# Software pipelining the last layer norm of an attention and expert block, with fewer tiles put aside

## The edit

Seven tiles are put aside instead of nine, at other steps of the loop; the three held tiles are 7, 8 and 9, two of them computed before the hidden layer; so tiles 10 to 15 compute their base product in the last stage, alternating with put-aside tiles. In the last stage VectorE adds the put-aside sum of tile s before it forms the shift of tile s - 1, and ScalarE applies tile s - 1 before Ln and Exp of tile s. In the loop the moments are taken at other steps, and the last half added in the loop moves behind the loss.

```diff
--- before.py
+++ after.py
@@ -46,15 +46,15 @@
 NSTEP = S_X2T + 31
 
 
-NST = 9
-
-HELD = (9, 11, 10)
-
-LAST = [9, 11, 10, 0, 1, 12, 2, 3, 13, 4, 5, 14, 6, 7, 15, 8]
+NST = 7
+
+HELD = (7, 8, 9)
+
+LAST = [7, 8, 9, 0, 10, 1, 11, 2, 12, 3, 13, 4, 14, 5, 15, 6]
 
 PART = (3, 7, 11, 14, 15)
 
-BSTEP = [32, 34, 36, 38, 40, 42, 44, 46, 48, 50, 52, 53]
+BSTEP = [33, 37, 42, 44, 45, 47, 49, 50, 52, 53]
 
 
 def build_program():
@@ -150,8 +150,7 @@
         bb = w3.bitcast(F32)[64:65, W3_BB:W3_BB + 1024]
 
         zf = [w2.bitcast(F32)[:, i * 1024:(i + 1) * 1024] for i in range(4)]
-        zf += [w4.bitcast(F32)[:, i * 1024:(i + 1) * 1024] for i in range(4)]
-        zf += [ekr.bitcast(F32)[:, i * 1024:(i + 1) * 1024] for i in range(NST - 8)]
+        zf += [w4.bitcast(F32)[:, i * 1024:(i + 1) * 1024] for i in range(NST - 4)]
 
         wc = ekr[:, 8192:16384]
 
@@ -496,6 +495,10 @@
                     t.matmul(pb[3][:, 0:512], w0(c), qt(n), start=True, stop=False)
                     t.matmul(pb[3][:, 0:512], w3[0:32, c * 128:c * 128 + 128], shf(ltb),
                              start=False, stop=True).then_inc(st_mm, 1)
+                if g == NSTEP - 1:
+
+                    t.wait_ge(mx_rd, 32)
+                    base_aside(5, 0, pb[2])
                 if g >= S_X2T and (g - S_X2T) % 2 == 0:
                     lt = (g - S_X2T) // 2
                     t.wait_ge(x2_ap, lt + 1)
@@ -509,20 +512,19 @@
                     mm.then_inc(x2t_mm, 1)
 
 
-            t.wait_ge(mx_rd, 32)
             t.wait_ge(eq_ex, 32)
-            base_aside(6, 0, pb[2])
-            base_aside(6, 1, pb[3])
+            base_aside(5, 1, pb[3])
             t.wait_ge(den_ln, 32)
-            base_aside(7, 0, pb[4])
+            base_aside(6, 0, pb[4])
             t.wait_ge(res_ad, 32)
             t.wait_ge(l_ch, 4)
             t.matmul(pb[6][:, 0:8], onesf_s[:], lsum[:, 0:8], start=True,
                      stop=True).then_inc(loss_mm, 1)
-            base_aside(7, 1, pb[5])
-            t.wait_ge(st_ad, 14)
-            base_aside(8, 0, pb[2])
-            base_aside(8, 1, pb[3])
+            base_aside(6, 1, pb[5])
+            for i, n_st in ((0, 10), (1, 12)):
+                t.wait_ge(st_ad, n_st)
+                for oh in range(2):
+                    base(HELD[i], oh, pb[2 * i + oh], False)
             t.wait_ge(d_wd, 16)
             t.wait_ge(e_ch, 2)
             t.wait_ge(x2t_ev, 16)
@@ -535,10 +537,9 @@
                                   xt[:, ltb * 4096 + kc * 512:ltb * 4096 + kc * 512 + 512],
                                   start=(kc == 0), stop=(kc == C - 1))
                 mm.then_inc(h_mm, 1)
-            for i, n_st in ((0, 12), (2, 16), (1, 18)):
-                t.wait_ge(st_ad, n_st)
-                for oh in range(2):
-                    base(HELD[i], oh, pb[2 * i + oh], False)
+            t.wait_ge(st_ad, 14)
+            for oh in range(2):
+                base(HELD[2], oh, pb[4 + oh], False)
 
             t.wait_ge(d_wu, 16)
             t.wait_ge(h_ev, 4)
@@ -653,22 +654,27 @@
                          bias=0.0, scale=1.0)
             a.activation(w3[0:64, W3_MSEL + 512:W3_MSEL + 1024], pb[7][0:64, 0:512],
                          AF.Identity, bias=0.0, scale=1.0).then_inc(m_ev, 1)
-            for i, lt in enumerate(LAST):
-                ls = lns(i)
-                a.wait_ge(agb, i + 1)
-                a.activation(ls[:, 14:15], ls[:, 13:14], AF.Ln, bias=epscol[:],
-                             scale=1.0).then_inc(lnb, 1)
-                a.wait_ge(lnb, i + 1)
-                a.activation(ls[:, 15:16], ls[:, 14:15], AF.Exp, bias=0.0,
-                             scale=-0.5).then_inc(rsb, 1)
-                a.wait_ge(nmb, i + 1)
-                if i >= 3:
-                    a.wait_ge(d_out[i % 3], 16 * (i // 3))
-                for oh in range(2):
-                    x = a.activation(zst[i % 3][:, oh * 512:oh * 512 + 512],
-                                     pb[2 * (i % 4) + oh][:, 0:512], AF.Identity,
-                                     bias=ls[:, 16:17], scale=ls[:, 15:16])
-                x.then_inc(o_ap, 1)
+
+            for s in range(LT + 1):
+                if s >= 1:
+                    i = s - 1
+                    ls = lns(i)
+                    a.wait_ge(nmb, i + 1)
+                    if i >= 3:
+                        a.wait_ge(d_out[i % 3], 16 * (i // 3))
+                    for oh in range(2):
+                        x = a.activation(zst[i % 3][:, oh * 512:oh * 512 + 512],
+                                         pb[2 * (i % 4) + oh][:, 0:512], AF.Identity,
+                                         bias=ls[:, 16:17], scale=ls[:, 15:16])
+                    x.then_inc(o_ap, 1)
+                if s < LT:
+                    ls = lns(s)
+                    a.wait_ge(agb, s + 1)
+                    a.activation(ls[:, 14:15], ls[:, 13:14], AF.Ln, bias=epscol[:],
+                                 scale=1.0).then_inc(lnb, 1)
+                    a.wait_ge(lnb, s + 1)
+                    a.activation(ls[:, 15:16], ls[:, 14:15], AF.Exp, bias=0.0,
+                                 scale=-0.5).then_inc(rsb, 1)
 
         @blk.vector
         def _(v):
@@ -818,7 +824,7 @@
                         pbb[7][:].rearrange("p (c l) -> p c l", c=C)).then_inc(x2t_ev, 1)
                     if lt in PART:
                         pending.extend((c, PART.index(lt)) for c in range(C))
-                n = len(pending) if g == NSTEP - 1 else 4 if g >= NSTEP - 3 else 1
+                n = len(pending) if g >= NSTEP - 2 else 1
                 for c, q in pending[:n]:
                     lo = PART[q - 1] + 1 if q else 0
                     b = (lo // 4) * 4096 + c * 512 + (lo % 4) * 128
@@ -826,7 +832,7 @@
                     v.bn_stats(mstat[:, c * 30 + q * 6:c * 30 + q * 6 + 6],
                                xt[:, b:b + (PART[q] + 1 - lo) * 128]).then_inc(mst_bn, 1)
                 del pending[:n]
-                if g - 1 in BSTEP:
+                if g - 1 in BSTEP and g < NSTEP - 1:
                     half_aside(BSTEP.index(g - 1), BSTEP.index(g - 1) % 2)
 
 
@@ -850,8 +856,8 @@
                             ALU.add).then_inc(l_ch, 1)
             v.wait_ge(l_ch, 3)
             v.tensor_add(lsum[:, 0:8], lsum[:, 0:8], lsum[:, 8:16]).then_inc(l_ch, 1)
-            half_aside(12, 2)
-            half_aside(13, 3)
+            half_aside(9, 1)
+            half_aside(10, 2)
             v.wait_ge(loss_mm, 1)
             v.tensor_reduce(pick[:, 0:1], pb[6][:, 0:8], AX.X, ALU.min).then_inc(e_ch, 1)
             v.wait_ge(e_ch, 1)
@@ -872,7 +878,7 @@
                          pick[0:64, 0:8]).then_inc(v_bd, 1)
             v.wait_ge(v_bd, 2)
             v.tensor_reduce(bdcol[:], pick[0:64, 8:16], AX.X, ALU.add).then_inc(v_bd, 1)
-            for i, b in ((14, 4), (15, 5), (16, 2), (17, 3)):
+            for i, b in ((11, 3), (12, 4), (13, 5)):
                 half_aside(i, b)
 
             v.wait_ge(d_cb, 16)
@@ -885,25 +891,33 @@
             v.tensor_add(w3[64:65, W3_MSEL + 512:W3_MSEL + 1024], pb[7][64:65, 0:512],
                          bb[:, 512:1024]).then_inc(mb_ad, 1)
             z_done = 0
-            for i, lt in enumerate(LAST):
-                ls = lns(i)
-                b0 = pb[2 * (i % 4)]
-                b1 = pb[2 * (i % 4) + 1]
-                v.wait_ge(out_mm, i + 1)
-                if lt < NST:
-                    v.tensor_add(b0[:, 0:512], b0[:, 0:512], zf[lt][:, 0:512])
-                    v.tensor_add(b1[:, 0:512], b1[:, 0:512], zf[lt][:, 512:1024]).then_inc(z_ad, 1)
-                    z_done += 1
-                    v.wait_ge(z_ad, z_done)
-                if i >= 4:
-                    v.wait_ge(o_ap, i - 3)
-                v.bn_stats(ls[:, 0:6], b0[:, 0:512])
-                v.bn_stats(ls[:, 6:12], b1[:, 0:512]).then_inc(bnb, 1)
-                v.wait_ge(bnb, i + 1)
-                v.bn_aggr(ls[:, 12:14], ls[:, 0:12]).then_inc(agb, 1)
-                v.wait_ge(rsb, i + 1)
-                v.scalar_tensor_tensor(ls[:, 16:17], ls[:, 12:13], -1.0, ls[:, 15:16],
-                                       ALU.mult, ALU.mult).then_inc(nmb, 1)
+            for s in range(LT + 1):
+                if s < LT:
+                    lt = LAST[s]
+                    b0 = pb[2 * (s % 4)]
+                    b1 = pb[2 * (s % 4) + 1]
+                    v.wait_ge(out_mm, s + 1)
+                    if lt < NST:
+                        v.tensor_add(b0[:, 0:512], b0[:, 0:512], zf[lt][:, 0:512])
+                        v.tensor_add(b1[:, 0:512], b1[:, 0:512],
+                                     zf[lt][:, 512:1024]).then_inc(z_ad, 1)
+                        z_done += 1
+                if s >= 1:
+                    i = s - 1
+                    ls = lns(i)
+                    v.wait_ge(rsb, i + 1)
+                    v.scalar_tensor_tensor(ls[:, 16:17], ls[:, 12:13], -1.0, ls[:, 15:16],
```

(11 more changed lines are left out.)

## What the kernel has to compute

```python
def _layernorm(x, axis=-1, eps=1e-5):
    m = jnp.mean(x, axis=axis, keepdims=True)
    v = jnp.var(x, axis=axis, keepdims=True)
    return (x - m) / jnp.sqrt(v + eps)

def _L0_ffn_ref(x, base_W, base_b, disc_mu, disc_sigma, down_W, down_b, up_W, up_b, conv_W, conv_b):
    ...
    base = jnp.einsum('btd,od->bto', x, base_W) + base_b
    m1 = x.mean(axis=1)
    m2 = (x * x).mean(axis=1)
    inv_var = 1.0 / (disc_sigma * disc_sigma)
    losses = (jnp.einsum('bd,ed->eb', m2, inv_var) - 2.0 * jnp.einsum('bd,ed->eb', m1, disc_mu * inv_var)
              + jnp.sum(disc_mu * disc_mu * inv_var, axis=1)[:, None]) / D
    idx = jnp.argmin(losses, axis=0)
    Wd, bd = (down_W[idx], down_b[idx])
    Wu, bu = (up_W[idx], up_b[idx])
    Wc, bc = (conv_W[idx], conv_b[idx])
    h = jax.nn.relu(jnp.einsum('btd,bdr->btr', x, Wd) + bd[:, None, :])
    a = jnp.einsum('btr,brd->btd', h, Wu) + bu[:, None, :]
    y = jnp.einsum('btd,bod->bto', a, Wc) + bc[:, None, :]
    return base + y

x = L0_attn_x                      # (8, 2048, 1024)
x = _layernorm(x + _L0_attn_ref(x, Wq, bq, Wk, bk, Wv, bv, Wo, bo, Wrf))
x = _layernorm(x + _L0_ffn_ref(x, base_W, ...))
```

## The kernel as it stood

| | us |
|---|---|
| median of 3 runs (lowest, highest) | 447.03 (446.56, 449.76) |
| the profiled execution, its own time | 447.7 |
| its span on the slowest core (3) | 446.2 |
| spans of the eight cores | 441.7 to 446.2 |
| TensorE busy (matmul) | 387.9 (87%) |
| VectorE busy | 231.0 (52%) |
| ScalarE busy | 194.3 (44%) |
| GpSimd busy | 61.5 (14%) |
| chain that ended last: TensorE, VectorE, issue, DMA, ScalarE | 71%, 13%, 6%, 4%, 3% |

### Profiler output for the unedited kernel

The page is one execution under the profiler, slowest core; times in us unless marked ns, Lnnn a source line. Parts: engine busy times, 40 slices in busy tenths (PEclk is TensorE's granted clock), DMA queues, the critical chain, the costliest instruction groups (busy, mean ns, idle before and its releaser), DMA issues.

```text
span 446.2 us, 6671 instructions; the slowest of 8 cores (441.7 to 446.2 us)
## 1 busy us (share of the span) xinstructions
PE 387.9 (87%) x2117; PEld 182.5 (41%) x2117; DVE 231.0 (52%) x461; ACT 194.3 (44%) x351; POOL 61.5 (14%) x72
## 2 busy tenths in 40 slices
PE   0599999989999989999999999999888789866670
PEld 0155555535444455544444444444343334322220
DVE  0046777740100284323455567777888840377664
ACT  1045555521111143387575666676432101165554
POOL 8400000000000020033332232333100050000000
PEclk9999999989999999999999999999999699988866
DMA  7999999999800000000000000000000049033433
GB/s 92 164 166 172 155 168 183 168 166 174 143 1 1 1 6 2 1 0 1 1 1 1 0 1 1 1 1 1 1 0 2 0 62 172 3 142 154 165 154 142
DMA packets 9427, 30.92 MB, mean 69 GB/s; under 512 B 1425, under 2 KB 2065, under 8 KB 8498
## 3 DMA queue, kind: packets, MB, share of 16 engines
q0 software_dynamic: 6368, 21.90, 30.9%
q1 hardware_dynamic: 3026, 8.61, 4.9%
HBM read 44.01 MB, written 8.39 MB: 117 GB/s over the span
## 4 chain that ended last, share of the span: by engine, by line
PE 71%; DVE 13%; issue 6%; DMA 4%; ACT 3%; POOL 1%; DVEq 1%; ACTq 0%; POOLq 0%
PE pb L349 13%; PE pb L430 13%; PE pb L321 13%; PE pb L454 11%; PE pb L409 6%; DMA w<-wk 3%; DVE lnst L900 3%; PE pb L497 2%; DVE lnst L901 2%; PE pb L506 2%; PE pb L485 2%; PE pb L335 2%; PE pb L442 2%; PE pb L337 2%; PE pb L533 2%
## 5 line engine op out<-in xcount | busy, mean ns | idle before, releaser
L321 PE MATMUL pb<-xt,w 128*128 128x512 bf16 x256 | 65.1, 398 | 16.0 <-DMA xt<-xT 14.3
L409 PE MATMUL pb<-w,xt 128*128 128x512 bf16 x256 | 68.2, 422 | 12.3 <-ACT yt L668 12.0
L454 PE MATMUL pb<-gt,ekr 128*128 128x512 bf16 x256 | 60.5, 379 | 3.0 <-DVE yt L783 3.0
L430 PE MATMUL pb<-xt,w 128*128 128x512 bf16 x256 | 60.5, 380 | 0.0
L349 PE MATMUL pb<-ekr,xr 128*128 128x512 bf16 x256 | 57.6, 387 | 0.9 <-ACT ekr L588 0.9
L953 POOL TENSOR_TENSOR ekr<-ekr,kring 128x512 bf16<-128x512 bf16 x32 | 36.9, 1152 | 111.0 <-ACT kring L627 111.0
L409 PEld LDWEIGHTS pb<-w,xt 128*128 128x128 bf16 x256 | 26.6, 106 | 49.4 <-issue 25.7
L583 ACT ACTIVATE kring<-pb,smallsb 128x512 bf16<-128x512 f32 x32 | 22.0, 687 | 51.7 <-PE pb L321 51.7
L321 PEld LDWEIGHTS pb<-xt,w 128*128 128x128 bf16 x256 | 24.0, 100 | 43.0 <-issue 22.2
L797 DVE TENSOR_REDUCE mx<-pb 128x8 f32<-128x512 f32 x32 | 22.0, 688 | 37.6 <-PE pb L442 37.6
L349 PEld LDWEIGHTS pb<-ekr,xr 128*128 128x128 bf16 x256 | 25.4, 100 | 31.7 <-issue 3.3
(11 more groups left out here) (139 smaller groups left out, 464.2 us busy)
## 6 DMA issues: line engine op xcount, KB each, us to landing
out<-yt SPq DMA_DIRECT2D x16, 512.0 KB, 2.7
xr<-xtok POOLq DMA_DIRECT2D x4, 1024.0 KB, 53.8
xt<-xT POOLq DMA_DIRECT2D x3, 1024.0 KB, 32.8
w<-wk POOLq DMA_DIRECT2D x8, 256.0 KB, 17.7
w<-wv POOLq DMA_DIRECT2D x1, 2048.0 KB, 74.9
w<-wo POOLq DMA_DIRECT2D x1, 2048.0 KB, 86.3
w<-wq POOLq DMA_DIRECT2D x1, 2048.0 KB, 97.8
w<-wbase POOLq DMA_DIRECT2D x1, 2048.0 KB, 31.0
```

What stands on the lines that cost most here:

```text
L321: mm = t.matmul(pb[i % 2][:, 0:512], w1[:, c * 1024 + kc * 128:c * 1024 + kc * 128 + 128], xt[:, ltb * 4096 + kc * 512:ltb * 4096 + kc * 5 ...
L409: mm = t.matmul(bank[:, 0:512], x2t(lt, kc), w1[:, wb:wb + 512], start=(kc == 0), stop=(alone and kc == C - 1))
L430: mm = t.matmul(pb[n % 2][:, 0:512], w2[:, wb:wb + 128], xt[:, xb:xb + 512], start=(kc == 0), stop=(kc == C - 1))
L454: mm = t.matmul(pb[5 + half][:, 0:512], phi((lt // 4) * 8 + c)[:, (lt % 4) * 128: (lt % 4) * 128 + 128], gt[:, c * 1024 + half * 512:c * 1 ...
```

## A guess before measuring

The prediction took the last stage to be bound by VectorE's order of work, within the last 100 us. Gains of 9 + 3.5 + 3 = 15.5 us from 447.0 gave 431.5 us, range 426 to 438.

## Measured

Run time went down by 3.2%.

| | before | after |
|---|---|---|
| median, us | 447.66 | 433.89 |
| ratio after to before (95% interval) | | 0.9682 (0.9634 to 0.9731) |
| span of the profiled execution, slowest core, us | 446.2 | 431.4 |
| spans of the eight cores, us | 441.7 to 446.2 | 429.3 to 431.4 |

Both medians are of 4 runs, one more than in the table ahead for the kernel before. One of the four runs of the kernel after took 495.0 us, with the cores of one die at a granted clock of 0.81 to 0.84 instead of 0.97, and the ratio leaves it out. The kernel became 3.2% faster, 14.2 us by the ratio; 15.5 were forecast. The table gives where the gain arises: the start of an instruction that marks a point of the program, as the median over the eight cores of the profiled execution (a single core lies up to 3 us off, as the cores of the kernel before do not run level).

What follows compares the result with a forecast made beforehand.

Steps and rivals of the forecast that it cites:

- 9 us in the last stage: Last stage: the next tile's adds fill VectorE's 0.8 us idle time before the shift; 53.6 to 44.6 us.
- The feared outcome: Last stage: six base products at TensorE's lower clock make it some 65 us, kernel about 452 us; slower given 0.02.
- The mis-sized term: Between choice of expert and last stage: two held tiles move ahead, freeing up to 7 us; conv weights limit it to 3.5.
- The third term: Ahead of the choice of expert: moments and one half tile less give about 2 us, the loop perhaps 1; 3 together.

## Afterwards

### Why the prediction was right, and where a term was off

The forecast was 431.5 us (426 to 438); the kernel takes 433.9, before 447.7. Its sum had three terms: 9 us in the last stage, 3.5 us between the index of the expert and that stage, and 3 us ahead of the index.

**The main cause: the order of VectorE's work in the last stage.** Before, VectorE finished one tile before it touched the next: add, statistics, aggregate, then 0.8 us of waiting for ScalarE, then the shift. With the next tile's adds in that wait, the stage fell from 53.55 to 43.6 us. With this order alone put into the kernel before, nine tiles still put aside, the kernel took 439.7 us against 448.0 and the stage 44.3 us; with the old order put back into the kernel after, it took 441.4 us against 433.9 and the stage 50.8. So the order carries some 8 of the 14 us. The forecast said 44.6 us for the stage, from 3.15 us for a tile with adds and 2.5 without. The trace has 2.81 and 2.66, so that a pair of tiles, one of each kind, fell from 6.53 to 5.47 us, by 1.06 us. The forecast had counted only the 0.8 us of idle time before the shift; the adds start 0.13 us after the aggregate does and so use nearly all of the 1.0 us from the aggregate to the shift, and the shift overlaps the end of the second add. The smaller number of put-aside tiles had little to do with it: 0.7 us in the new order.

**The feared outcome did not come.** Six base products instead of four in the last stage could have made TensorE the limit, if its clock had stayed at the lower level. On the slowest core it did begin low, after 2.9 us of idle time, and then rose; up to 393.4 us the chain of waits goes over TensorE there. Windows of the kernel after (matmul, weight load, VectorE, ScalarE, GpSimd busy; granted clock; DMA):

```profile
381.00:387.00 6.00, 5.66 (x13) 1.75 (x13) 3.17 (x8) 1.95 (x4) 0.00 (x0) 0.50 0.00 0
...
400.00:410.00 10.00, 8.77 (x40) 3.67 (x39) 7.91 (x18) 7.25 (x16) 0.00 (x0) 1.00 0.41 165
```

From 400 us on the clock is whole, with 8.8 of 10 us busy; before the change the same window had 6.6 us at 0.83. On the other cores the first window had a clock of 0.69 to 0.95. (The forecast put the clock of this stage before the change at 0.7 to 0.83; windows of that trace give 0.76 to 0.87.) TensorE has four bank pairs to run ahead in, and VectorE waited for it 1.1 us ahead of one shift and 1.8 us ahead of the first statistics, no more. So the forecast was right to expect more work with fewer gaps.

**The mis-sized term: between the index of the expert and the last stage.** 3.5 us were forecast from moving two held tiles (32 matmuls, 7 us) ahead of the hidden layer, 1.7 came: from the index to the sums of the product of up and conv weights with the biases it is 24.4 us instead of 26.1 (times behind the index are medians of each core's own difference). The forecast took those 7 us as free until the conv weights land, and stopped there. Two things were left out.

The larger is TensorE's queue ahead of the hidden layer. Four half tiles moved in and only two put-aside halves went: 40 base matmuls stand there instead of 24, and the hidden layer starts 9.85 us behind the index instead of 4.95. The 40 begin at the lower clock after 4.5 us without work, and take 10.1 to 11.7 us instead of 8.8. The change moved that pause to where it costs: before, TensorE idled for 4.3 us ahead of the last transposes, and the 24 base matmuls behind them took 7.4 us on the slowest core while VectorE still worked on the loss; after, the transposes and 16 base matmuls are done earlier, and the pause stands ahead of the loss. So the last matmul of the product starts 23.55 us behind the index instead of 25.55.

The other is the row of the conv bias. It is gathered behind the conv weights, landed 14.4 us after its issue, and is then added on one partition in 1.2 us, and the sums wait for that. Before, this addition was ready 23.0 us behind the index, 3.1 us before the sums; after, it is ready at 24.3 us, and the sums follow at 24.4. Without the conv bias the sums came at 23.85 us, 0.55 us sooner, and no more, as TensorE was next. So of the 1.8 us that are missing, some 1.25 go to TensorE's queue and 0.55 to the bias.

That the conv weights allowed what the forecast said, a further run shows: kept busy by 20 unused matmuls in the pause, TensorE reached the hidden layer about 3 us earlier and then waited for the conv weights, and the product's last matmul started 21.75 us behind the index, 3.8 us sooner than before the change. But the sums still waited for the bias and came at 23.7 us, and the kernel took 434.2 us, no less. Two limits lie within a microsecond: taking away either one gives 0.55 to 0.7 us at the sums and little or nothing at the end. Taking away both was not tried. Still the move is needed: with all held tiles behind the hidden layer the kernel took 437.2 us.

**The third term was right in sum and wrong in its parts.** 3 us were forecast ahead of the index, 2.8 came. About 2 of them were to come from moments no longer in front of the last shift and one half tile less, perhaps 1 from the loop. The loop gave 2.0 us by its last residual add. The moments gave 0.45 us at the index: the last shift came 1.5 us earlier against the last add, but the same moments then stood in front of the last copy of the transposes, which used to wait for TensorE. With the moments put back the kernel took 434.2 us against 433.9. The loop's 2.0 us were not tried by a run of their own, but the traces account for them: from the first to the last residual add TensorE, on the slowest core, was busy for 121.7 of 124.7 us before, and after for 118.2 of 122.7, with 72 base matmuls instead of 88. The two halves fewer save 3.5 us of work, and 1.5 us more of waiting at the new steps take a part of it back.

### What to carry to other kernels

Where an engine waits for another inside each tile, put the next tile's independent work into that wait: expect about the smaller of wait and work as the gain. Here 1.2 us of adds went into the 1.0 us between aggregate and shift, and a pair of tiles became 1.06 us shorter. Work taken from in front of one step of an engine that works in order lands in front of another; ask what that next step was waiting for, and count only the slack it had. When a chain is shortened, list all that must arrive at its end, small rows and their additions too, since the last of them sets the new end. And when work moves ahead of a wait, count what it delays there: 7 us moved here made the step behind it start 4.9 us later.

### What the runs showed of the hardware

After pauses of 3.1 and 4.5 us TensorE ran at the lower clock for a time, and that cost 1.3 to 2.9 us. In the variant with all held tiles behind the hidden layer, 8 matmuls at the lower level and 3.1 us of waiting were followed on the slowest core by a hidden layer of 10.0 us instead of 7.1 (granted clock 0.71 in that stretch). With 20 matmuls in the 4.5 us pause ahead of the loss the 40 behind it took 8.8 us, without them 10.1 to 11.7 (on the slowest core of the kernel after the granted clock was 0.66 from 353 to 358 us). A matmul of 512 columns followed the one before after 0.43 us at the lower level (1.2 GHz) and 0.217 at the upper (2.4 GHz).

The Trainium skill ("TensorE: Matmul & The Clock Gate", section "What's actually happening") says that "the default state is throttled, and activity releases the throttle"; the traces agree, by the granted clock of 0.50 behind the 2.9 us pause on the slowest core of the kernel after and 1.00 from 400 us on. Its section "Wait — 56ns, not 53.3ns?" gives 426.7 and 215.7 ns from start to start for 512 columns at the two levels, and the 0.43 and 0.217 us here agree.

The gathered row of the conv bias, the last of seven gathers in one queue, took 14.4 us to land, longer than the conv weights ahead of it (11.3 us, the median of four). That its place in the queue is the reason is not shown; an order with the bias first was not tried.
